# Two chunks of the feed-forward part begun inside the attention's last round, and a mixture that adds its experts' rows to the output by DMA

**Profiler page.** One profiled execution on the slowest core, in us unless ns is written; L12 is line 12 of the kernel. 1 busy time (PEld: TensorE's weight loads), 2 busy tenths in 40 slices (PEclk: granted clock), 3 DMA queues, 4 the chain that ended last, 5 costly groups with the idle time before them and its releaser, 6 DMA issues. The chain is left out here.

```text
span 784.9 us, 15752 instructions
## 1 busy us (share of the span) xinstructions
PE 660.7 (84%) x5534; PEld 550.3 (70%) x5534; DVE 489.1 (62%) x1333; ACT 348.4 (44%) x975; POOL 270.5 (34%) x280
## 2 busy tenths in 40 slices
PE   5698899999999999997688488999847882999975
PEld 5586778788887878775567356666536881888865
DVE  5679775775767575769576468777677331343353
ACT  2456366565646565655033145556411231443320
POOL 3055466343323333333000263443300771000572
PEclk8999999999999999998679579999956995899998
DMA  9110200000000000000176033443110102241154
GB/s 288 48 62 2 75 2 8 0 7 0 0 7 0 7 0 0 0 1 1 60 197 166 15 80 86 96 94 90 36 55 0 35 17 72 79 116 51 47 76 50
DMA packets 52587, 39.72 MB, mean 51 GB/s; under 512 B 4709, under 2 KB 46699, under 8 KB 52542
## 3 DMA queue, kind: packets, MB, share of 16 engines
q1 hardware_dynamic: 47278, 29.65, 13.7%
q0 software_dynamic: 4688, 8.24, 5.6%
q10 hardware_dynamic: 576, 1.25, 0.4%
HBM read 18.63 MB, written 5.77 MB: 31 GB/s over the span
## 5 line engine op out<-in xcount | busy, mean ns | idle before, releaser
L380 POOL TENSOR_TENSOR probs<-probs,rec 128x1024 f32<-128x1024 f32 x64 | 121.3, 1896 | 219.7 <-DVE rec L821 219.7
L466 ACT ACTIVATE probs<-psS,nmx 128x256 f32<-128x256 f32 x256 | 118.2, 482 | 3.1 <-DVE nmx L812 3.1
L2167 DVE TENSOR_TENSOR m_a<-m_s,m_psU 128x256 f32<-128x256 f32 (+1 forms) x96 | 42.2, 442 | 66.7 <-ACT m_s L1980 66.6
L1980 ACT ACTIVATE m_s<-m_psG 128x256 f32<-128x256 f32 (+1 forms) x96 | 38.6, 402 | 94.4 <-PE m_psU L1892 94.4
L812 DVE TENSOR_REDUCE nmx<-psS 128x4 f32<-128x1024 f32 x64 | 77.6, 1214 | 1.1 <-PE psS L602 1.1
L602 PE MATMUL psS<-k,q 64*128 64x256 f32 x512 | 72.9, 404 | 3.4 <-ACT probs L466 3.4
L613 PE MATMUL psT<-ident,probs 128*128 128x128 f32 x512 | 70.2, 282 | 2.9 <-POOL probs L380 2.9
L613 PEld LDWEIGHTS psT<-ident,probs 128*128 128x128 f32 x512 | 60.2, 146 | 4.8 <-POOL probs L380 4.6
L476 ACT COPY probs<-psT 128x512 f32<-128x512 f32 x64 | 37.5, 586 | 58.7 <-PE psT L613 56.0
L629 PE MATMUL psM<-probs,v 128*64 128x128 f32 x512 | 54.9, 291 | 8.4 <-DVE probs L817 6.5
L1884 POOL DMA_INDIRECT k1T<-expert_out,m_slot x32 | 30.7, 958 | 89.5 <-DMA expert_out<-m_eo 80.0
(11 more groups left out here) (272 smaller groups left out, 1684.9 us busy)
## 6 DMA issues: line engine op xcount, KB each, us to landing
s_kc<-k1T SPq DMA_DIRECT2D x16, 256.0 KB
s_k_blocks<-k1T SPq DMA_DIRECT2D x64, 48.0 KB
s_q_blocks<-s_q1T POOLq DMA_DIRECT2D x64, 48.0 KB, 2.2
sgu_raw<-in_L_ffn_rg SPq DMA_DIRECT2D x8, 256.0 KB, 3.5
sgu_raw<-in_L_ffn_ru SPq DMA_DIRECT2D x8, 256.0 KB, 4.3
rd<-in_L_ffn_rd SPq DMA_DIRECT2D x8, 256.0 KB, 4.9
s_k_blocks<-zeros SPq DMA_DIRECT2D x1, 2048.0 KB, 13.2
s_q_blocks<-zeros SPq DMA_DIRECT2D x1, 2048.0 KB, 9.9
```

Source lines behind the costliest of these rows:

```text
L380: pool.tensor_tensor(part, part, rec[:, unit % 2, :].rearrange("p (h k) -> p h k", k=1).to_broadcast([P, 4, 256]), ALU.mult).then_inc(prob ...
L466: last = act.activation(pr[:, slot, r, i, :], psS[:, unit, r, 256 * i:256 * i + 256], ACT.Exp, bias=nmx[:, unit, h:h + 1], accum_out=total ...
L1980: act.activation(s[:, k % 2, 0:n], psG[:, k % 2, 0:n], ACT.Silu).then_inc(s_ready, 1)
L2167: dve.tensor_tensor(dst, s[:, k % 2, 0:n], psU[:, k % 2, 0:n], ALU.mult).then_inc(a_ready, 1)
```

**Starting point.**

| what | before |
|---|---|
| time, median of 3 runs | 780.92 us (780.27 to 782.05) |
| profiled execution, its own time | 786.68 us |
| its span | 784.9 us |
| mean granted TensorE clock | 0.919 |
| TensorE matmuls busy | 660.7 us (84%) |
| VectorE busy | 489.1 us (62%) |
| ScalarE busy | 348.4 us (44%) |
| GpSimd busy | 270.5 us (34%) |
| scatters to `gathered` on GpSimd, 32 | 31.5 us busy, 986 ns each |
| gathers from `expert_out` on GpSimd, 32 | 30.7 us busy, 958 ns each |

**Reference program.**

```python
x = x + cross_attention_0(layernorm(x), ctx)   # 16 heads of 64, two batches at a time, 128 memory rows
x = x + ffn_0(layernorm(x))                    # h -> layernorm(h) * gamma + beta; fc1 (128x512), silu, fc2
x = x + cross_attention_1(layernorm(x), ctx)   # 16 heads of 8
x = x + mixture(layernorm(x))                  # below

def ffn_0(h):                                  # h is already normalised once
    n = layernorm(h) * gamma + beta
    return h + 0.5 * (silu(n @ w1 + b1) @ w2 + b2)

def mixture(x):                                # 2048 tokens, E = 8 experts, 2 per token
    probs = softmax(rmsnorm(x) @ router_w.T)
    topk_p, topk_i = top_k(probs, 2)
    rw = topk_p / sum(topk_p)
    capacity = int(1.25 * 2048 / 8)            # 320 tokens per expert
    xg = x[dispatch]                           # the first 320 tokens that chose the expert
    eout = (silu(xg @ rg) * (xg @ ru)) @ rd    # per expert, 128 -> 512 -> 128
    routed = zeros.at[dispatch].add(eout * w)
    shared = (silu(x @ sg) * (x @ su)) @ sd    # 128 -> 1024 -> 128
    return shared + routed
```

**Change tried.**

1. In attention 0's last round the reciprocals of the softmax sums come ahead of the copies of their group; the statistics of the first twelve batches are computed earlier in the round; and the two chunks 0 and 1 of the feed-forward part are normalised, transposed and split there, with the up products of chunk 0 in the scores' PSUM banks.
2. The two inverse roots of a row (of the variance, and of the variance after the first norm) are taken in one chain on a tensor of two rows, and a Newton step has three instructions instead of four.
3. The feed-forward part starts from there, with two buffers for the activated chunk.
4. In the mixture three shared rounds come before the experts and one after. Each token's row in DRAM carries three more numbers (its index, its first choice, the gap of its two logits), from which the weights of the slots are computed; ScalarE scales an expert's result, and GpSimd adds it to the output in DRAM by 24 indirect transfers, expert after expert; the last shared round's result is added by two transfers at the end. The transposes of gathered rows are done pair by pair among the experts, and the loop over the experts is unrolled.

```diff
-def root_step(dve, chain, y, tmp):
-    v, t = tmp[:, 0, :], tmp[:, 1, :]
+def root_step(dve, chain, y, v, t):
     chain.add(dve.tensor_tensor(t, y, y, ALU.mult)).wait()
-    chain.add(dve.tensor_tensor(t, t, v, ALU.mult)).wait()
-    chain.add(dve.tensor_scalar(t, t, -0.5, 1.5, ALU.mult, ALU.add)).wait()
-    chain.add(dve.tensor_tensor(y, y, t, ALU.mult)).wait()
+    chain.add(dve.scalar_tensor_tensor(t, t, -0.5, v, ALU.mult, ALU.mult)).wait()
+    chain.add(dve.scalar_tensor_tensor(y, t, 1.5, y, ALU.add, ALU.mult)).wait()
...
+    # guess() with both=True
+    chain.add(dve.tensor_scalar(v[:, 0, :], variance, LN_EPS, None, ALU.add))
+    chain.add(dve.tensor_scalar(v[:, 1, :], variance, 1.0 + LN_EPS, LN_EPS * LN_EPS, ALU.mult, ALU.add))
...
-FILLS_LAST = ["pv0", "v3", "wo", "pv1", "pv2", "pv3", "pv4", "pv5", "pv6", "pv7", "pv8", "wo'"]
+FILLS_LAST = ["pv0", "v3", "wo", "pv1", "pv2", "pv3", "pv4", "f0", "pv5", "f1", "pv6", "pv7", "pv8", "wo'"]
+FRONT_AT = 4
...
     # attention_round, TensorE
+    elif g in (FRONT_AT, FRONT_AT + 1):
+        transpose_front(r, g - FRONT_AT)
+    elif g >= 6:
+        up_front(2 * (g - 6))
+        up_front(2 * (g - 6) + 1)
     transpose_probs(g % 4, quad)
...
     # attention_round, VectorE
+    if r.last and g in (FRONT_AT + 1, FRONT_AT + 2):
+        lo_of_front(r, g - FRONT_AT - 1)
+    if r.last and g < 7:
+        dve.wait_ge(probs_scaled, quad)
+        invert_total(quad + 1, (g + 1) % 2)
     if not (r.first and g == 0):
         keep_attended(r, g)
...
     copy_pT(quad, g % 2)
-    if not (r.last and g == 7):
+    if not r.last:
         invert_total(quad + 1, (g + 1) % 2)
...
     # feed_forward, TensorE
-    transpose_in(0)
-    up(0)
-    transpose_in(1)
     up(1)
-    for c in range(CHUNKS - 2):
-        transpose_in(c + 2)
-        down(c)
-        up(c + 2)
-    down(CHUNKS - 2)
-    down(CHUNKS - 1)
+    transpose_in(2)
+    down(0)
+    up(2)
+    transpose_in(3)
+    down(1)
+    up(3)
+    down(2)
+    down(3)
...
     # mixture
-    SH_ROUNDS = B * P // N // 4
+    SH_ROUNDS = B * P // N // 2
     EX_ROUNDS = E // 2
+    EARLY_ROUNDS = SH_ROUNDS - 1
...
-    for i in range(SH_ROUNDS):
+    for i in range(EARLY_ROUNDS):
         body(Section("shared", i))
-    if before_experts:
-        before_experts()
-    body(Section("expert", 0))
-    with engine.Fori(1, EX_ROUNDS - 1) as i:
-        body(Section("expert", i))
-    body(Section("expert", EX_ROUNDS - 1, last=True))
-    for i in range(SH_ROUNDS):
-        body(Section("shared", i, 1, last=i == SH_ROUNDS - 1))
+    before_experts()
+    for i in range(EX_ROUNDS):
+        body(Section("expert", i, last=i == EX_ROUNDS - 1))
+    body(Section("shared", EARLY_ROUNDS, last=True))
...
     # mixture, GpSimd, after the scatters
-    for b in range(2):
-        pool.wait_ge(eo_stored[b], 32 * EX_ROUNDS)
-    for t in range(B):
-        for c in range(TOP):
-            pool.indirect_dma_start(picked[:, c, t, :], None, m.expert_out,
-                                    bass.IndirectOffsetOnAxis(ap=slot[:, c, t:t + 1], axis=0)).then_inc(picked_in[t // 4], 16)
+    pool.wait_ge(weights_ready, 1)
+    pool.wait_ge(stored, 64)
+    for e in range(E):
+        pool.wait_ge(expert_read, e + 1)
+        at_least(pool, added, 16 * len(SLOT_TILES) * e)
+        for c, (at, rows) in enumerate(SLOT_TILES):
+            pool.indirect_dma_start(out_rows, bass.IndirectOffsetOnAxis(ap=token[0:rows, e, c:c + 1], axis=0),
+                                    eo[0:rows, e % 2, c, :], None, bounds_check=B * P - 1, oob_is_err=False,
+                                    compute_op=ALU.add).then_inc(added, 16)
+    pool.wait_ge(added, 16 * len(SLOT_TILES) * E)
+    for b in range(2):
+        pool.wait_ge(late_ready, b + 1)
+        t = LATE + 2 * b
+        pool.dma_start(out[t:t + 2].rearrange("b s d -> s b d"), late_part[:, 2 * b:2 * b + 2, :], accum_op=ALU.add).then_inc(late_added, 16)
```

More of the change, by code:

```diff
@@ L112, in guess @@
     def guess(self):
-        root_guess(self.dve, self.chain, self.m.rstd[:, self.a:self.z], self.m.mean_var[:, self.a:self.z, 1], LN_EPS, self.tmp)
-    def step(self):
[L116 to L126, removed]
+        variance = self.m.mean_var[:, self.a:self.z, 1]
+        self.chain.add(self.dve.tensor_scalar(self.v[:, 0, :], variance, LN_EPS, None, ALU.add))
+        if self.both:
+            self.chain.add(self.dve.tensor_scalar(self.v[:, 1, :], variance, 1.0 + LN_EPS, LN_EPS * LN_EPS, ALU.mult, ALU.add))
+        self.chain.wait()
+        root_guess(self.dve, self.chain, self.y, self.v, self.t)
+    def step(self):
+        root_step(self.dve, self.chain, self.y, self.v, self.t)
     def finish(self):
@@ L476, in copy_pT, with scale_front @@
                 act.copy(pT[:, g % 2, 1, :, :], psT[:, 1, :].rearrange("p (t s) -> p t s", t=4)).then_inc(pT_ready[1], 1)
+            def scale_front(r, c):
+                bank, n = r.fill(f"f{c}")
+                act.wait_ge(misc_full[bank], n + 1)
+                if c == 0:
+                    used, count = r.fill("v3")
+                    act.wait_ge(misc_done[used], count + 1)
+                at_least(act, ff.hT_ready, c)
+                for dst in (h_front, ff.hT[:, c, 0, :]):
+                    last = act.activation(dst, psM[:, bank, :], ACT.Identity, scale=cols[:, R_GA:R_GA + 1], bias=cols[:, R_BE:R_BE + 1])
+                last.then_inc(misc_done[bank], 1)
             before = Round(-1)
@@ L507, in attention_round @@
                         exps(quad + 2, (g + 2) % 4)
+                    if r.last and g in (FRONT_AT, FRONT_AT + 1):
+                        scale_front(r, g - FRONT_AT)
+                    if r.last and g == 6:
+                        act.activation(touched[:], cols[:, 0:1], ACT.Silu)
             attention_round(rounds[0])
@@ L633, in attend, with transpose_front, up_front @@
                 last.then_inc(misc_full[bank], 1)
+            def transpose_front(r, c):
+                bank = opened(r, f"f{c}")
+                pe.wait_ge(ff.n2_ready, c + 1)
+                for t in range(4):
+                    last = pe.transpose(psM[:, bank, t * P:(t + 1) * P], (xs if t < 2 else cs)[:, t % 2, :], ident[:])
+                last.then_inc(misc_full[bank], 1)
+            def up_front(f):
+                pe.wait_ge(probs_ready, 8 * PAIRS - 1 + f // 2)
+                if f == 0:
+                    pe.wait_ge(ffn_set, 1)
+                    pe.wait_ge(ff.hT_ready, 1)
+                product(ff.psY[:, f, :], halves(w1f, slice(f * P, (f + 1) * P)),
+                        (ff.hT[:, 0, 0, :], ff.hT[:, 0, 1, :])).then_inc(ff.y_full, 1)
             before = Round(-1)
@@ L831, in keep_attended, with norms_front, lo_of_front @@
                 last.then_inc(misc_done[bank], 1)
+            def norms_front(r, c):
+                if c:
+                    bank, n = r.fill("f0")
+                    dve.wait_ge(misc_full[bank], n + 1)
+                for t in range(4):
+                    i = 4 * c + t
+                    last = dve.tensor_scalar((xs if t < 2 else cs)[:, t % 2, :], x[:, i, :], mean_var[:, i, 0:1], ff.rstd_both[:, i:i + 1],
+                                             ALU.subtract, ALU.mult)
+                last.then_inc(ff.n2_ready, 1)
+            def lo_of_front(r, c):
+                bank, n = r.fill(f"f{c}")
+                dve.wait_ge(misc_done[bank], n + 1)
+                dve.tensor_tensor(ff.hT[:, c, 1, :], h_front, ff.hT[:, c, 0, :].bitcast(F32), ALU.subtract).then_inc(ff.hT_ready, 1)
             before = Round(-1)
@@ L1019, in scale_h @@
                 def scale_h(c):
[L1020 to L1024, removed]
+                    act.wait_ge(h_full, c - 1)
+                    act.wait_ge(hT_ready, c)
+                    act.wait_ge(y_full, (c - 1) * FT)
+                    for dst in (h[:], hT[:, c % 2, 0, :]):
+                        last = act.activation(dst, psH[:, c % 2, :], ACT.Identity, scale=m.cols[:, m.gamma:m.gamma + 1],
+                                              bias=m.cols[:, m.beta:m.beta + 1])
+                    last.then_inc(h_copied, 1)
                 def silu(c):
@@ new lines, in norms, with lo_of_h, prepare @@
+                        last = dve.tensor_scalar(n2[:, t, :], m.x[:, i, :], m.mean_var[:, i, 0:1], m.rstd_both[:, i:i + 1], ALU.subtract, ALU.mult)
+                    last.then_inc(n2_ready, 1)
+                def lo_of_h(c):
+                    dve.wait_ge(h_copied, c - 1)
+                    dve.tensor_tensor(hT[:, c % 2, 1, :], h[:], hT[:, c % 2, 0, :].bitcast(F32), ALU.subtract).then_inc(hT_ready, 1)
+                def prepare(c):
+                    rows = m.x[:, c * CH:(c + 1) * CH, :]
+                    for t in range(CH):
+                        i = c * CH + t
+                        chain.add(dve.tensor_scalar(n1[:, t, :], m.x[:, i, :], m.mean_var[:, i, 0:1], m.rstd[:, i:i + 1], ALU.subtract, ALU.mult))
+                    chain.wait()
```

(105 more changed lines are left out.)

278 lines of the change are left out of this document (119 added, 159 removed).

**Predicted.** It took the kernel as bound by TensorE (84% busy), except where it waits for the routing of tokens. Savings of 20 (mixture) + 11 (feed-forward) + 1 (reciprocals) = 32 us gave 749 us, range 737 to 766.

**Outcome.** Run time went down by 5.1%.

The changed kernel takes 741.1 us (median of 4 runs, 740.3 to 741.41) against 780.68 us: 0.9488 of the time, 95% interval 0.9472 to 0.9505, or 39.6 us less. The two profiled spans differ by more, 784.9 − 739.3 = 45.6 us, because the profiled execution of before was a long one (786.68 us, where its timed runs took 780.27 to 782.05 us).

A forecast was written before the change was run, and what follows sets the result against it.

The forecast's parts named there:

- the two main terms: Savings of 20 us in the mixture and 11 us in the feed-forward part.
- Mixture, 20 us predicted: Mixture: third shared round fills the first wait, adding transfers replace the end gathers; span ends near 765, not 784.9.
- a shared round: Mixture: 16 tiles, two of them in 1.89 us, and 7.3 us of down products, 22.4 us together.
- the experts with their transposes: Mixture: the experts take 60 us and transposes put among them about 4 us more, ending near 735.
- the tail: End of the mixture: the adding store of the last shared round's two halves takes one landing, about 5 us.
- the transfer that lands at 764.9: End of the mixture before the change: the last of 32 gathers, said to land at 760.0 + 4.9 us.
- Feed-forward part, 11 us predicted: Feed-forward start: chunk 0 is ready to be activated at once; 11 us counted, as not all is kept.
- 13 us of earlier SiLU: Feed-forward part: the first SiLU starts at 400.8, some 13 us after the stage begins; now it can start at once.
- 2 us that the blanking transfers would keep: Feed-forward part: transfers blanking the second attention's blocks still fill 0.83 of the DMA engines from 410 to 422.
- Reciprocals, 1 us predicted: First attention's last round: reciprocals moved ahead gain 1 us.
- The way to a slower kernel: Mixture experts: additions wait for each other, 14 us per expert instead of 9, about 796 us; chance of slower 0.04.

**Why the prediction was right.**

It said 749 us (737 to 766) for a measured 741.1 us; the two main terms had the right mechanism. The mixture was sized nearly right, the feed-forward part too low, and two smaller terms missed in opposite directions.

The main cause of the measured gain is in the mixture, in two changes that need each other. The third round of shared matmuls, moved ahead of the experts, fills the wait for the scattered rows, and adding the experts' results to the output by DMA takes away the 32 gathers behind the last expert. With both, the kernel takes 741.1 us; with the additions in the old order 756.41 us; with the new order but the gathers kept 769.85 us; with neither (all of these behind the changed front) 764.74 us. So the pair is worth 23.6 us there, the additions alone 8.3, the order alone −5.1. These runs come from three timings on chips that differ by some 3 us; by the ratios to the kernel before on the same chip the pair is worth 20.5 us, the additions alone 8.1, the order alone −6.1. The second cause is the feed-forward part, 16 to 17 us shorter.

- *Mixture, 20 us predicted.* Measured 22.9 us between the two profiles (211.36 to 188.46 us), 21.3 us against the old mixture run again behind the changed front (209.80 us), and 0.9691 of the time for the mixture changed alone. The steps held: a shared round takes 21.9 us (22.4 said), the experts with their transposes 64.9 us (60 + 4 said), the tail 7 us (5 said). The forecast's own steps add up to an end at 763, and it wrote 765. It also took the transfer that lands at 764.9 for the last gather; it is the 24th of the 32, the last one was issued at 770.2, and the last shared products of the kernel before waited for the 24th. Neither slip changes the mechanism. The wait at the end cost clock too: behind it, from 767.6 on, the granted clock was 0.80 after 0.99, and the last 64 down products took 8.79 us, which take 7.31 us now.
- *Feed-forward part, 11 us predicted: the step that was mis-sized.* It was taken as 13 us of earlier SiLU less 2 us that the blanking transfers would keep. The stage got 16.6 us shorter (49.54 to 32.95 us). The first SiLU does come 13.3 us earlier after the stage's start. The transfers keep 3.0 us, as the sync engine is still issuing them when the computing is done. The prediction left out the pace: from the first SiLU to the end of the computing it is 29.3 us instead of 35.9 us. In the kernel before, SiLU waited three times, 10.8 us in all, for the down products of the chunk before, with its single buffer and bank; with two that wait is gone. 13.3 + 6.6 − 3.0 gives 16.9. How much of the 6.6 us is the second buffer's, and how much comes from norms moved out of the stage (VectorE is busy in it for 25.63 us instead of 33.15), no run separates. The terms do not stand alone either: with one buffer put back the stage took 46.8 us and the kernel 755.67 us, since scaling and SiLU share ScalarE's order.
- *Reciprocals, 1 us predicted.* The reciprocals themselves gain more: with them put back behind the copies it is 38.4 us from the first to the last scaling of the round instead of 33.7 us. (That kernel took 744.92 us, but on a slower chip; its ratio is that of the whole.) But the prediction put the cost of the chunks' work that was moved into the round at nothing, and this work takes the gain and more: the round takes 45.73 us (47.0 with the old mixture behind it), where the attention and feed-forward part of before, run again with the changed mixture, took 44.72 us for it. The 2.0 us by which it got shorter between the two profiles came with the clock, 0.82 in the one and 1.00 in the other.
- *The roots, not counted.* The last round begins 3.3 us earlier. With the attention of before put back, chain of roots included, its first scaling starts at 339.73 as before (339.68); in the six profiles with the new chain it starts at 335.0 to 337.5. The trace of the first round shows where: three Newton steps there took 2.70, 3.36 and 4.04 us before and take 2.14, 2.15 and 2.30 us now. In the last of them, before, two instructions one after the other were held by GpSimd's work, for 1.91 and 1.71 us; of the shorter step only one is held, for 1.91 us. No run changed the chain by itself.
- *The way to a slower kernel*, additions that take 14 us per expert, did not happen: they take 8.0 us, beside matmuls that need as long. Its price of 796 us also left out the 12 us that the prediction counted for the parts ahead. The second attention did not suffer from the earlier front, 135.79 us against 136.60 us.
- *The total.* The terms by the two profiles sum to 45.6 us, the timed medians differ by 39.6, because the profiled execution of before was 6 us longer than its median. Against the old stages as they ran again in the two kernels that change only the front or only the mixture, the start gains 3.4 us, the last round loses 1.0, the feed-forward part gains 16.0 (48.95 to 32.95 us) and the mixture 21.3, and the second attention, whose own roots were changed in both, nothing: 39.6 us. In the profile of before the last round was 3.0 us longer than when it ran again, its last projection at a lower clock (5.98 us instead of 3.84 us), the mixture 1.6, the second attention 0.9 and the feed-forward part 0.6. So the 8 us between forecast and result are 5 us of the feed-forward part, 3.4 us of the roots and 1.3 us of the mixture, less 2 us of the last round. That the last round took back a part of what the others were short of is luck.

The Trainium skill, page "DMA: Bandwidth & Descriptors", section "Rules for kernel authors", says that an accumulating DMA reads its destination and writes it later, so that another access of the same bytes has to wait for its semaphore. That is why the additions go expert after expert; no run here tried them without the wait, and the trace has its price, 1.9 to 4.4 us of GpSimd waiting for each expert's landing.

**What to carry to other kernels.**

Ask of a moved piece of work what stands at the other end: filling one wait made the kernel slower, 769.85 us instead of 764.74 us, as long as 32 transfers had to follow the last producer, and dropping those gave a third of the gain as long as the wait stayed. When a stage starts earlier, look for the buffer that sets its pace next; the earlier start shortened the stage by 16.6 us with the second buffer and by 3 us without it (the second buffer without the earlier start was not run). And work put into a round that looks half idle is paid for in its chain of groups, here 3 to 5 us, until something else in that chain is shortened.

**What the runs showed of the hardware.**

- An indirect transfer of 128 rows of 128 floats that adds to DRAM keeps GpSimd for 1.56 us in most cases (64 rows 1.44 us; the mean of all 24 is 1.58, and the longest took 2.24), one that only scatters rows of about that length for 0.98 us; each is followed by 0.30 us of issue. The adding ones landed in 3.2 us (median).
- VectorE instructions of 0.17 us were held by a GpSimd instruction until its end. In the kernel before, a step of the root chain on 128x12 elements takes 0.17 us, and 1.91 us when the scaling of 128x1024 elements has just begun (VectorE, then GpSimd, in order of time):

```profile
363.05 1.91 DVE L75 TENSOR_SCALAR root_tmp<-root_tmp 128x12 int32<-128x12 int32 x1
```

```profile
363.04 1.89 POOL L380 TENSOR_TENSOR probs<-probs,rec 128x1024 f32<-128x1024 f32 x1 [2.46 <-DVE rec L821]
```

  In the first round a GpSimd MEMSET held the next instruction of the chain as well, a TENSOR_SCALAR; in the changed kernel the SCALAR_TENSOR_TENSOR in its place ran beside the same MEMSET in 0.17 us (before, VectorE and GpSimd; then the changed kernel, VectorE and GpSimd):

```profile
83.52 1.91 DVE L83 TENSOR_TENSOR root_tmp<-root_tmp 128x12 f32<-128x12 f32 x1
85.46 1.71 DVE L84 TENSOR_SCALAR root_tmp<-root_tmp 128x12 f32<-128x12 f32 x1
```

```profile
83.51 1.90 POOL L380 TENSOR_TENSOR probs<-probs,rec 128x1024 f32<-128x1024 f32 x1 [3.27 <-DVE rec L821]
85.34 1.81 POOL L1149 MEMSET select<- 128x2048 bf16 x1
```

```profile
80.89 1.91 DVE L80 SCALAR_TENSOR_TENSOR root_tmp<-root_tmp 128x12 f32<-128x12 f32 x1
82.84 0.17 DVE L81 SCALAR_TENSOR_TENSOR roots<-root_tmp,roots 128x12 f32<-128x12 f32 x1
```

```profile
80.88 1.89 POOL L378 TENSOR_TENSOR probs<-probs,rec 128x1024 f32<-128x1024 f32 x1 [1.64 <-DVE rec L854]
82.72 1.80 POOL L1189 MEMSET select<- 128x2048 bf16 x1
```

  The Trainium skill, page "SBUF — State Buffer", section "SBUF: two separate sides", calls the port pair that the two engines share an exclusive lock, held for a whole instruction; on VectorE's side it names instructions in a two-port mode, and those with two SBUF inputs against a GpSimd instruction that reads SBUF. The rows agree as far as they go: the instruction with two inputs is held by the scaling, which reads SBUF, and not by the MEMSET. Which mode the TENSOR_SCALARs ran in no row shows. In the changed kernel's last round the chain's steps fall between the scalings and take 0.18 us.
- Issuing one transfer that spreads a constant over 1 MB kept the sync engine for 6.03 us, where two that blank 2 MB each kept it for 0.77 and 0.66 us, and a part of the kernel waited 3 us for that at its end.
